# Moving a GpSimd key copy behind the contexts, and filler matmuls ahead of them, in a two-layer attention and expert kernel

### What does this kernel compute?

```python
x = x + tanh(g_xattn[0]) * L0_xattn(layernorm(x), ctx)
x = x + tanh(g_ffn[0])   * L0_ffn(layernorm(x))      # 8 experts, top 2
x = x + tanh(g_xattn[1]) * L1_xattn(layernorm(x), ctx)
x = x + tanh(g_ffn[1])   * L1_ffn(layernorm(x))      # 16 experts, top 2, and a shared one

# attention, cut to its core
q_big  = einsum('bshk,hkq->bshq', (x @ Wq.T).reshape(B, S, H, K), w_kc_q)  # layer 0: rope(q_big)
kv_r   = apply_rope(kv_c, sin_k, cos_k)
q_r    = einsum('bshq,hqr->bhsr', q_big, W_qr)
k_r    = einsum('bld,hdr->bhlr', kv_r, W_kr)
attn   = softmax(einsum('bhsr,bhlr->bhsl', q_r, k_r))
ctx_c  = einsum('bhsl,bld->bhsd', attn, kv_r)                # the "contexts"
ctx    = einsum('bhsd,hkd->bhsk', ctx_c, w_kc_kv)
out    = ctx.transpose(0, 2, 1, 3).reshape(B, S, H * K) @ Wo.T
```

### What does the change do?

In layer 0 the key move waits for all sixteen contexts instead of for the last scores, and it stands behind the first two experts' lower parts in GpSimd's program. In both layers TensorE gets fifteen filler matmuls of 64 columns (`keep`), whose result nobody reads: six ahead of the last pair's first transposes, five between its two sets of transposes and four behind the second set.

```diff
             def turn_keys():
-                pool.wait_ge(at[0].s, 2 * HP)
+                pool.wait_ge(at[0].c, NB)
                 later = slice(NB // 2, NB)
...
                 for e in range(2):
                     gate_up(e, e)
                     down(e, e)
+                pool.wait_ge(s.wd, 2)
+                turn_keys()
                 whole_stream(2 * n + 1, 0, xnT)
...
             normalise(at[0])
-            turn_keys()
             lower_parts(0)
...
-            def transposes(s, i, banks):
+            def transposes(s, i, banks, between=None):
 
                 for h in range(2):
+                    if h and between:
+                        between()
                     pe.wait_ge(s.p, 2 * i + h + 1)
...
             def context_and_output(s, n):
 
+                def keep(count):
+
+                    for _ in range(count):
+                        nc.tensor.matmul(psum[context_bank(NB // 2 + early - 1)][:, (HP - 1) * S:HP * S], ident[:],
+                                         ident[:, 0:S], start=True, stop=True)
+
                 early = 3
...
                 for k in range(early):
                     context(s, k, slice(0, HP - 1))
-                transposes(s, HP - 1, (6, 7))
+                keep(6)
+                transposes(s, HP - 1, (6, 7), lambda: keep(5))
+                keep(4)
                 pe.wait_ge(s.t_ev, 2 * HP)
```

### What does the profiler show before the change?

One profiled execution on the slowest core, in us unless ns is written; L12 is line 12 of the kernel. 1 busy time (PEld: TensorE's weight loads), 2 busy tenths in 40 slices (PEclk: granted clock), 3 DMA queues, 4 the chain that ended last, 5 costly groups with the idle time before them and its releaser, 6 DMA issues.

```text
span 490.6 us, 9499 instructions
## 1 busy us (share of the span) xinstructions
PE 446.0 (91%) x3392; PEld 358.4 (73%) x3392; DVE 336.7 (69%) x773; ACT 192.2 (39%) x379; POOL 206.3 (42%) x179
## 2 busy tenths in 40 slices
PE   4989999999999699998999989999979999799940
PEld 4855765765765279987989978888729998789930
DVE  6957866866865775779777856556576768676643
ACT  3331232232242440333433246666466432366620
POOL 1695325325325500264563003534118611766274
PEclk9999999999999899999999999999989979999985
DMA  8420220220422700001210145241231230357764
GB/s 272 133 79 1 79 77 0 77 77 1 140 85 63 246 1 2 0 1 33 65 33 0 55 165 168 83 136 57 94 132 65 98 109 11 99 172 169 134 206 137
DMA packets 22223, 43.61 MB, mean 89 GB/s; under 512 B 3408, under 2 KB 12752, under 8 KB 22192
## 3 DMA queue, kind: packets, MB, share of 16 engines
q1 hardware_dynamic: 19936, 37.03, 22.8%
q0 software_dynamic: 2256, 6.16, 5.7%
HBM read 35.06 MB, written 8.13 MB: 88 GB/s over the span
## 4 chain that ended last, share of the span: by engine, by line
PE 62%; DVE 12%; POOL 10%; issue 10%; DMA 3%; ACT 1%; POOLq 1%; SPq 0%; DVEq 0%
PE ps L612 12%; PE ps L613 11%; PE ps L614 11%; PE ps L749 6%; PE ps L670 3%; POOL fg L593 3%; PE ps L727 2%; PE ps L680 2%; PE ps L690 2%; POOL probs L480 2%; POOL experts_split L503 1%; DMA X<-x 1%; POOL xg L582 1%; PE ps L620 1%; PE ps L1058 1%
## 5 line engine op out<-in xcount | busy, mean ns | idle before, releaser
L471 POOL TENSOR_TENSOR qc<-qc,qs 128x512 f32<-128x512 f32 x32 | 40.3, 1283 | 69.8 <-DVE qs L1625 69.8
L612 PE MATMUL ps<-xs_hi,A_hi 128*128 128x512 f32 x128 | 52.6, 411 | 1.7 <-DVE xs_lo L1558 1.5
L480 POOL TENSOR_TENSOR probs<-probs,rowrec 128x512 f32<-128x512 f32 x28 | 28.6, 1043 | 60.5 <-DVE rowrec L1598 60.5
L613 PE MATMUL ps<-xs_lo,A_hi 128*128 128x512 f32 x128 | 50.0, 391 | 0.0
L614 PE MATMUL ps<-xs_hi,A_lo 128*128 128x512 f32 x128 | 50.0, 391 | 0.0
L1586 DVE TENSOR_REDUCE rowmax<-ps 128x8 f32<-128x512 f32 x32 | 21.9, 686 | 28.6 <-PE ps L670 28.6
L582 POOL DMA_INDIRECT xg<-xn_rows,idx x31 | 30.0, 968 | 26.6 <-DVE idx L1890 13.9
L1567 DVE TENSOR_TENSOR N_lo<-ps,N_hi 128x512 fp32r<-128x512 f32 (+2 forms) x32 | 17.5, 548 | 30.2 <-ACT N_hi L1166 30.2
L503 POOL TENSOR_TENSOR experts_split<-experts_raw,experts_split 128x768 fp32r<-128x768 f32 (+1 forms) x16 | 29.1, 1839 | 19.2 <-ACT experts_split L1166 19.2
L612 PE MATMUL ps<-N_hi,PT_hi 128*128 128x256 f32 x128 | 36.4, 284 | 0.0
L613 PE MATMUL ps<-N_lo,PT_hi 128*128 128x256 f32 x128 | 36.2, 283 | 0.0
(11 more groups left out here) (223 smaller groups left out, 1236.1 us busy)
## 6 DMA issues: line engine op xcount, KB each, us to landing
W<-attn SPq DMA_DIRECT2D x8, 672.0 KB, 4.1
W<-attn SPq DMA_DIRECT2D x16, 320.0 KB, 4.0
W<-attn SPq DMA_DIRECT2D x8, 608.0 KB, 3.9
y_rows<-yout SPq DMA_DIRECT2D x15, 256.0 KB, 3.0
WF<-ffn SPq DMA_DIRECT2D x8, 384.0 KB, 3.0
experts_raw<-ffn SPq DMA_DIRECT2D x2, 1536.0 KB, 7.3
experts_raw<-ffn SPq DMA_DIRECT2D x2, 1152.0 KB, 5.7
y_rows<-no_rows SPq DMA_DIRECT2D x1, 1920.0 KB, 11.1
```

The source lines that it names most:

```text
L471: nc.gpsimd.tensor_tensor(qc[:, j, tk], qc[:, j, tk], qs[:, 1 - j, tk], ALU.add).then_inc(at[0].turned, 1)
L480: nc.gpsimd.tensor_tensor(part, part, rowrec[:, 4 * h:4 * h + 4, :].unsqueeze(3).to_broadcast([P, 4, 2, L]), ALU.mult).then_inc(s.p, 1)
L612: nc.tensor.matmul(dst, lhs[0], rhs[0], start=start, stop=False)
L613: nc.tensor.matmul(dst, lhs[0], rhs[1], start=False, stop=False)
```

### How long did it take before?

| | before |
|---|---|
| time, median of 3 (lowest, highest) | 492.74 us (492.16, 495.68) |
| the profiled execution: its time, its span | 492.36 us, 490.6 us |
| mean granted TensorE clock | 0.966 |
| TensorE matmuls busy | 446.0 us (91%), 3392 instructions |
| VectorE, ScalarE, GpSimd busy | 336.7, 192.2, 206.3 us |
| shares of the chain that ended last | PE 62%, DVE 12%, POOL 10%, issue 10%, DMA 3% |
| 128-column bridging matmuls (L620) | 170, 23.2 us busy |

### Faster or slower?

The edit saved 0.66% of the run time.

| | before | changed |
|---|---|---|
| time, median of 9 | 492.74 us | 490.46 us |
| lowest, highest | 491.55, 495.68 us | 487.85, 491.13 us |
| ratio, 95% interval | | 0.9934 (0.9913 to 0.9956) |
| the profiled execution: its time, its span | 492.36, 490.6 us | 490.92, 489.1 us |

A forecast was written before the change was run, and what follows sets the result against it. Between scores and contexts TensorE was taken not to bound but to wait for VectorE's normalisation, slowed in layer 0 by GpSimd's splits. Gains of 1.7 + 0.4 + 0.1 = 2.2 us gave 490.5 us, from 488.7 to 492.4.

The forecast's parts named there:

- The term of 1.7 us: Layer 0, last head pair: both normalisations, freed of GpSimd's expert splits, take 692 instead of 1551 ns each, giving back 1.7 us.
- The clock term: Transposes and first context before the contexts: fillers hold the clock, saving about 0.4 us in layer 0, 0.1 in layer 1.
- The filler's price: TensorE's gaps before the contexts: six fillers of 64 columns need at most 0.8 us and should fit in every gap.
- The rival: Output products: fillers postpone the clock's fall into them, costing 2 us in each layer, 494.5 us; no separate chance given.

### Why was the prediction right?

**The outcome and its main cause.** The kernel went from 492.74 to 490.46 us, a ratio of 0.9934 (0.9913 to 0.9956), that is 3.2 us by the ratio and 2.3 us by the medians, where 2.2 us and 490.5 us had been forecast, "same" within 1%. That the medians meet it so closely is partly luck: in the repeat the same two kernels lay 3.8 us apart (493.35 and 489.52 us), and the forecast put a filler at half its price and left out what the fillers give outside the contexts. The main cause is that GpSimd's four splits of the first experts' weights no longer lie under VectorE's normalisation of layer 0's last probabilities. With the key move put behind the contexts, the splits start 2.6 us ahead of layer 0's last scores (156.79 against 159.39) instead of 4.5 us behind them (162.70 against 158.15) and are done before it. With that move alone and no filler, layer 0's stretch from its last scores to its first output product fell from 17.7 to 17.9 us to 15.4 to 15.5 us, and the kernel measured 0.9926 and 0.9962 of before in two comparisons.

**The term of 1.7 us** (two normalisations of 1551 ns that would take the 692 ns of layer 1). It came exactly: from the start of the first to the end of the second they took 3.97 us before (162.90 to 166.87) and 2.25 us after (164.14 to 166.39). That contention was the reason, and not the place of the copy, was shown with the changed kernel and its splits held back until the last pair's exponentials: the keys still moved late, and the normalisations took 1.07 and 0.82 us. They end 0.55 us after the running split, there and in the kernel before. The Trainium skill, page "SBUF — State Buffer", section "SBUF: two separate sides", says that of a VectorE operation with two inputs in SBUF and a GpSimd operation that reads SBUF, the one that starts first gets a shared port pair for the whole instruction, and the other is blocked. The traces agree, but for 0.14 us: 0.69 us becomes the rest of the running split plus 0.55, and the split behind takes 1.18 instead of 0.73, so each ends its own length less 0.14 us after the other.

**The clock term** (0.4 us in layer 0, 0.1 in layer 1, both given to the fillers). In layer 0 the size was about right, the attribution wrong. Behind the second normalisation the changed kernel gained 0.64 us: 0.20 until the contexts start (1.79 to 1.59 us) and 0.44 in them (7.40 to 6.96). The key move alone had all of it and more, 1.40 and 6.96 us: with TensorE's two waits 1.11 and 0.90 us long instead of 2.03 and 1.70, the clock held by itself in one profile and fell for 3.4 us only in the other. The waits alone do not decide it, since in layer 1 they are the same without fillers and the clock fell in five profiles of five. There the fillers do keep the clock at 1.00, in six profiles of six, and make the stage a steady 15.83 us, where the five without them show 15.63 to 16.25. Their use there is between a loss of 0.2 and a gain of 0.4 us.

**The filler's price** was the mis-sized step. From 170 bridging matmuls in 23.2 us it was put at 0.13 us each at most, six within 0.8 us; measured are 1.55 us for six, 0.26 each, with 64 columns and not 128. The profile has two matmul records for every `matmul` call on f32 data (30 calls added 60 records), so the 170 stood for 85 calls. They no longer fit into the shortened waits. The six delay the first set of transposes, to 0.26 us after the normalisation instead of 0.06, but that is off the path: the second normalisation starts 1.56 us after the first either way. On the path are the five and the four behind them: the second set starts 0.21 us after its normalisation instead of 0.06, and the contexts 1.59 us instead of 1.40, which is the 0.2 us that the changed kernel's stages lose against the best without fillers.

**The rival** (the fillers put the fall of the clock off into the output products, 494.5 us) did not happen: no profile of the changed kernel had a window under 1.00 from the last scores to the products' end. Its mechanism was not seen in any of the eleven profiles: every fall of the clock at the contexts ended before the output products began. What the profiles do show is that a fall within the contexts is not free, as the rival took it to be. In the unchanged kernel's second profile the half-clock stretch of layer 1 lasted 6.8 us instead of 3.4, and the stage took 16.20 us instead of 15.63. With the fillers but the key move left early, layer 0 took 18.51 us when the clock fell and 17.16 when it did not.

**What stays open.** The fillers alone, with GpSimd as before, measured 0.9931 and 0.9951, about 2.5 us faster, and by layer 0.9973 and 0.998. The two stages they act on do not show it in full: two profiles give 34.35 and 32.99 us in sum against 33.54 and 33.88 before. The granted clock of all executions says more than these two: its mean is 0.974 or more in 38 of 39 executions with fillers in both layers, in 13 of 75 of the unchanged kernel and in 1 of 18 with the key move alone, and within one kernel 0.01 more of it went with 1.6 us less. By that slope some 2 us of the fillers' gain would go with the clock, an estimate from a correlation; which stages it lies in, one or two profiles of a kernel can't say. Part of the gain lies far behind the contexts. From the first gather of expert rows to the first read-back, five profiles of kernels with fillers in both layers have 50.3 to 51.4 us (mean 50.8), six of kernels without or with one layer's 51.1 to 52.0 (mean 51.7); the two groups overlap. What joins 60 more matmul records to 0.9 us there was not found; a kernel with as many fillers at a harmless place was not tried. The stretches in front of layer 0's last scores vary from 157.7 to 159.9 us without order, and the routing takes 1.2 us more where its half-clock stretch is 6.8 us long. So of the outcome's 3.2 us some 2.3 are shown in layer 0's stage; the rest is 0.9 with an interval of about 1 on either side, and by the medians nothing is left. The two effects do not add up either: the key move alone gives 1.9 and 3.7 us, the fillers alone 2.4 and 3.4, both together 3.2 and 4.4, by the ratios.

### What carries over to other kernels?

When one operation takes 1.55 us in one stage and 0.69 in another, compare what the neighbour engine is doing at its start before anything else; moving a job that nobody waits for can be worth more than shortening the slow one. Before a filler is placed, take its time from calls and not from records, and measure the wait with the other changes in: here the key move had halved the wait that the fillers were made for. A difference of 1 us between two traces needs a second trace of each, for the half-clock stretches alone come as 0, 3.4 or 6.8 us in one and the same kernel. Where the mean clock of every execution is at hand, compare it too: it shows whether the profiled execution is a usual one.

### What did the runs show of the hardware that was not expected?

- A 128x512 VectorE product with both operands in SBUF that starts while GpSimd subtracts ends 0.55 us after that GpSimd instruction, whatever was left of it: 0.69 us became 0.82, 1.07, 1.49 and 1.61. GpSimd's next instruction pays as well, 0.45 us (0.73 to 1.18, and 1.27 to 1.72).
- A filler of 64 columns took 0.26 us at 2.4 GHz (1.55 us for six) and 0.45 at 1.2 GHz (1.81 us for four), so fillers behind a fall of the clock cost nearly twice their price on the path.
- In layer 1 the clock fell in five profiles of five without fillers, at waits of TensorE of 1.11 and 0.90 us, and in none of six with fifteen fillers in and behind these waits. In layer 0 eleven fillers in waits of 2.03 and 1.70 us left 0.55 and 0.64 us idle, and the clock fell in two profiles of three.
- The granted clock's falls between the start and the last stage had two lengths in eleven profiles, 3.4 and 6.8 us, with the same kernel showing both. The Trainium skill's page "TensorE: Matmul & The Clock Gate", section "What's actually happening", gives two levels of the clock, 1.2 and 2.4 GHz, and the windows that lie wholly inside a stretch agree, with 0.50 or 1.00.
